# Graph attention on one core: value products of two key groups in one go, and a new order of a step's items

## The chip, the cores and the metric

The kernel runs on one core of a Trainium2 chip. The metric is the time of one execution in microseconds (us), lower is better. Times are medians of several runs; the profile is of one further execution.

## What is computed

Eight graphs of 1024 nodes with 128 features, four heads of 32 features each. Attention goes only along the edges of an adjacency matrix; then comes the output projection, a residual and a layer norm.

```python
Q = jnp.einsum('bnd,hde->bhne', x, Wq)      # K and V likewise
scores = jnp.einsum('bhne,bhme->bhnm', Q, K) / sqrt(32)
scores = jnp.where(adj[:, None] > 0, scores, -jnp.inf)
attn = softmax(scores, axis=-1)
heads = jnp.einsum('bhnm,bhme->bhne', attn, V)
x = layernorm(x + concat(heads) @ Wo.T + bo)
```

All arrays are 32-bit: x is (8, 1024, 128), adj is (8, 1024, 1024).

## The kernel before

**Steps and tiles.** The work is cut into 16 steps (0 to 15); a step is 512 query nodes of one graph, so two steps are one graph. A step has 32 score tiles: key block `mt` of 128 nodes (eight of them) times head `h` (four). Tile t is block t // 4, head t % 4. The four tiles of one key block are a *group*.

**A tile** is two matmuls of TensorE (PE) into one of three PSUM banks: the mask (L373, bf16) and keys times queries (L374). The query side carries in a 97th row the negative maximum of the query's row (the *shift row*). ScalarE (ACT) takes the exponential into `probs` (L461), a ring of four groups.

**Value products** (L383): for each group four matmuls with 32 output columns, one for each head, side by side in the array, into `heads_acc`. Each is two passes in the trace, so a group has eight records. Before, group g of a step follows tile 4g + 7, and group 7 follows tile 3 of the next step.

**Denominators.** The sum over keys is taken in three stages. GpSimd (POOL) adds the `probs` of four groups at a time to `prob_sums` (L260, six additions a step, called add 1, 2, 3, 5, 6, 7 here by their group). VectorE (DVE) adds the two halves (item `combine`, L560), which waits for the last addition of the step before. PE multiplies by ones (item `denoms`, L431, 32 output columns too), which waits for `combine`; so does POOL's add 1 of the step. ACT copies the result, DVE takes reciprocals (L568, four items `recip`), POOL divides (L341, item `divide`), PE projects (L439), DVE and POOL do the norm's statistics.

**Row maxima.** For the *next* step PE computes all scores again in the other layout (item `max`, L398: 16 jobs a step of two matmuls with 512 columns); DVE subtracts the mask and takes the maximum in one pass (L545). These go through `job`, two PSUM slots used in turn by every item of `JOBS`: `max`, `shift`, `q`, `k`, `v`, `denoms`, `project`. A job waits until the slot's last user has been read out. When all 16 are there, `shift` (L407) transposes them, ACT copies them, and SyncE (SP) writes the four shift rows by DMA (L304). Tile 0 of the next step waits for these rows.

**Queries, keys, values.** In the even steps 0 to 12 the next graph's products are made: `q`, `v`, `k` (L411, L418). ACT rounds q and k to a high part (L492), DVE subtracts to get the low part (L553, item `low`), and SP then copies them into the stacks with twelve DMAs each (L245). After `k` they lie in SP's queue ahead of the shift rows.

**Order.** `TABLE` says after which tile of a step each other item comes: `(10, ("denoms",))` is after tile 10. `order(s)` makes the list of one step from it, and leaves out what a step does not need. Every engine walks this same list and takes its own items, so an item's place is its place in the queue of each engine that it concerns; what is not on an engine does not move that engine. In the last step POOL's additions go to DVE, and `denoms`, `recip`, `divide` and `project` come five tiles later. Item `drain` is ACT's copy of `heads_acc` (L466) and POOL's addition of bias and residual, `res_bias` (L336). Item `pow` is POOL's part of the norm, L345 to L351, which it does just ahead of `res_bias`.

Of the kernel before, what the change touches and what calls it, by code (L numbers as in the profile page):

```python
# [18 lines left out]


TABLE = [
    (0, ("mask", 1, 2)), (0, ("mask_cols", 1, 0)), (0, ("max", 1, 1, 0)), (2, ("max", 1, 1, 1)),
    (2, ("max", 1, 1, 2)), (3, ("max", 1, 1, 3)), (3, ("drain",)), (4, ("q",)), (4, ("v",)), (4, ("mask_cols", 1, 1)),
    (4, ("copy", "q")), (6, ("low", "q")), (6, ("combine",)), (6, ("copy", "v")), (7, ("max", 1, 2, 0)),
    (10, ("mask", 1, 3)), (10, ("denoms",)), (10, ("max", 1, 2, 1)), (10, ("copy", "denoms")), (10, ("recip", 0)),
    (10, ("recip", 1)), (11, ("max", 1, 2, 2)), (12, ("mask_cols", 1, 2)), (12, ("recip", 2)), (12, ("k",)),
    (12, ("copy", "k")), (13, ("max", 1, 2, 3)), (15, ("low", "k")), (16, ("mask_cols", 1, 3)), (17, ("add", 1)),
    (17, ("max", 1, 3, 0)), (18, ("recip", 3)), (18, ("max", 1, 3, 1)), (18, ("add", 2)), (19, ("mask", 2, 0)),
    (21, ("max", 1, 3, 2)), (22, ("max", 1, 3, 3)), (22, ("add", 3)), (24, ("shift",)), (24, ("copy", "shift")),
    (26, ("divide",)), (26, ("max", 2, 0, 0)), (26, ("max", 2, 0, 1)), (27, ("norm", 2)), (27, ("add", 5)),  # L30
    (28, ("mask", 2, 1)), (28, ("max", 2, 0, 2)), (29, ("add", 6)), (29, ("project",)), (30, ("add", 7)),
    (30, ("max", 2, 0, 3)), (31, ("pow",)),
]


def build_kernel(nc, x, x_cols, adj, adj_cols, wq, wk, wv, wo_t, bo, out):
    B, N, E = x.shape
    H = wq.shape[1] // 32
# [5 lines left out]
    MT = N // P  # L44
    TILES = MT * H
    LAST = STEPS - 1
# [24 lines left out]
    def order(s):  # L71

        if s < 0:
            return BEFORE
        if s == STEPS:
            return AFTER
        after = {j: [] for j in range(TILES)}
        combine_at = next(j for j, item in TABLE if item == ("combine",))
        for j, item in TABLE:
            kind, arg = item[0], item[1] if len(item) > 1 else None  # L80
            if kind in ("q", "k", "v") or arg in ("q", "k", "v"):
                wanted = s % 2 == 0 and s < STEPS - 2
            elif kind in ("max", "mask"):
                wanted = s + arg < STEPS
            elif kind in ("mask_cols", "shift") or arg == "shift":
                wanted = s + 1 < STEPS
            elif kind == "norm":
                wanted = s >= 2
            else:
                wanted = s >= 1 or kind == "add"  # L90
            if kind == "add" and s == LAST:
                j, wanted = max(H * arg + H - 1, combine_at + 1), arg < MT - 1
            if s == LAST and (kind in ("denoms", "recip", "divide", "project") or arg == "denoms"):
                j = min(j + 5, TILES - 1)
            if wanted:
                after[j].append(item)
        items = []
        for j in range(TILES):
            items.append(("scores", j))
            if j % H == H - 1:  # L100
                g = j // H - 1
                if g >= 0:
                    items.append(("values", s, g))
                elif s >= 1:
                    items.append(("values", s - 1, MT - 1))
            items += after[j]
        return items

# [2 lines left out]
    for s in range(-1, STEPS + 1):  # L111
        of = {}
        for item in order(s):
            if item[0] in JOBS:
                of[item[0]] = n
            if item[0] == "max":
                max_job[s + item[1], item[2], item[3]] = n
            listed.append((s, item, of[item[1]] if item[0] in ("copy", "low") else n))
            n += item[0] in JOBS
# [9 lines left out]
    with ExitStack() as ctx:  # L129
        def sb(name, shape, dt):  # L130
            return ctx.enter_context(nc.sbuf_tensor(name, shape, dt))
# [15 lines left out]
        mask = sb("mask", [P, NB, N], BF16)  # L147
        adj_cols_in = sb("adj_cols_in", [P, 2, 2, HALF], I32)
        mask_cols = sb("mask_cols", [P, 2, MT, HALF], BF16)
# [9 lines left out]
        values = [sb(f"values{i}", [P, MT, P], F32) for i in range(2)]  # L159
# [8 lines left out]
        denoms = sb("denoms", [P, HALF], F32)  # L168
# [450 lines left out]
```

## Time and profile before

| | |
|---|---|
| median of 3 runs | 645.9 us (645.62 to 646.58) |
| the profiled execution, whole | 646.23 us |
| its span, first to last instruction | 644.4 us |
| PE busy | 611.0 us, 95% of the span |
| PE clock granted, mean of the span | 0.964 of full speed |
| step 5 (odd), tile 0 to tile 0 of step 6 | 34.14 us |
| step 6 (even, with q, v, k) | 39.32 us |
| start-up, to tile 0 of step 0 | 54.2 us |
| end, from the last denominators' products to the end of the span | 19.65 us |

In the rows below, times are us from the start of the span. A row of the timeline gives start, length, engine, line, operation, what is written and read, shapes, and the number of instructions merged in it; in brackets, the engine's idle time before it and what ended it. PE matmuls are pipelined: a row's length is no cost, the distance between starts is. PE clock 1.00 is 2.4 GHz.

### The profile page before, as it was taken

How to read it: one execution, taken by the hardware profiler on the slowest of the kernel's cores; microseconds unless marked ns; L12 is line 12 of the kernel's file. 1: busy time of each engine (PE TensorE's matmuls, PEld its weight loads, DVE VectorE, ACT ScalarE, POOL GpSimd, SP SyncE). 2: the span in 40 equal slices, each digit the busy share in tenths (PEclk: the TensorE clock that was granted, in tenths of full speed). 3: DMA queues.
4: the chain of work that ended last, by engine and by line, in shares of the span. 5: the costliest groups of instructions: out<-in, count | busy, mean ns of one | idle time of the engine just before them, and what ended most of it. 6: DMA issues, size and time to landing. Idle time of an engine off the chain costs nothing.

```text
span 644.4 us, 9376 instructions
## 1 busy us (share of the span) xinstructions
PE 611.0 (95%) x3033; PEld 278.4 (43%) x3088; DVE 460.5 (71%) x763; ACT 480.1 (74%) x793; POOL 488.5 (76%) x179
## 2 busy tenths in 40 slices
PE   4489999999999999999999999999999999999992
PEld 1236443544445353444445443544445453434331
DVE  1486568776877778777877779667887768786584
ACT  3225878778878888877878788887888787887762
POOL 5000888968898888968899788968989688999921
PEclk9558999999999999999999999999999999999997
DMA  8955864388545865478644774377654775340011
GB/s 265 234 173 179 210 186 156 123 219 222 165 131 174 216 183 180 126 210 197 200 152 149 217 209 149 117 231 188 199 178 136 220 193 174 101 129 2 17 33 34
DMA packets 58241, 105.94 MB, mean 164 GB/s; under 512 B 6096, under 2 KB 23376, under 8 KB 58192
## 3 DMA queue, kind: packets, MB, share of 16 engines
q1 hardware_dynamic: 57616, 103.77, 54.8%
q10 hardware_dynamic: 576, 1.57, 1.1%
q8 instruction: 24, 0.39, 0.2%
q14 instruction: 25, 0.20, 0.1%
HBM read 75.83 MB, written 4.19 MB: 124 GB/s over the span
## 4 chain that ended last, share of the span: by engine, by line
PE 91%; issue 2%; ACTq 2%; ACT 2%; DMA 1%; DVE 1%; POOL 0%; SPq 0%; POOLq 0%; DVEq 0%
PE scores L374 20%; PE job L398 20%; PE heads_acc L383 20%; PE scores L373 17%; PE job L411 5%; PE job L431 3%; PE job L418 3%; PE job L439 2%; ACTq L245 2%; PE job L407 1%; ACT y_norm L524 1%; DMA x_t<-x_cols 1%; DMA wk_sb<-wk 1%; DVE masked_scores L545 0%; ACT mask L501 0%
## 5 line engine op out<-in xcount | busy, mean ns | idle before, releaser
L545 DVE CUSTOM_DVE_ANT_0 masked_scores<-job,mask 128x1024 bf16<-128x1024 f32 x256 | 306.5, 1214 | 130.7 <-PE job L398 128.6
L461 ACT ACTIVATE probs<-scores 128x512 f32<-128x512 f32 x512 | 281.5, 598 | 105.5 <-PE scores L374 101.1
L260 POOL TENSOR_TENSOR prob_sums<-prob_sums,probs 128x2048 f32<-128x2048 f32 x60 | 274.9, 4582 | 10.5 <-ACT probs L461 2.7
L374 PE MATMUL scores<-q_stack,k_stack 97*128 97x512 f32 x512 | 278.9, 585 | 0.0
L260 POOL TENSOR_TENSOR prob_sums<-probs 128x2048 f32<-128x2048 f32 x30 | 137.2, 4574 | 116.5 <-ACT probs L461 100.4
L398 PE MATMUL job<-k_stack,q_stack 96*128 96x512 f32 x512 | 175.3, 434 | 14.3 <-DMA k_stack<-k_lo 10.8
L373 PE MATMUL scores<-mask_cols,minus_ident 128*128 128x512 bf16 x457 | 178.3, 390 | 0.3 <-ACT probs L461 0.3
L383 PE MATMUL heads_acc<-probs,values 128*32 128x512 f32 x1024 | 138.0, 604 | 0.0
L398 PEld LDWEIGHTS job<-k_stack,q_stack 96*128 96x128 f32 x512 | 93.6, 198 | 92.9 <-DVE row_max L545 35.0
L373 PEld LDWEIGHTS scores<-mask_cols,minus_ident 128*128 128x128 bf16 x512 | 49.6, 97 | 174.9 <-ACT probs L461 95.4
L374 PEld LDWEIGHTS scores<-q_stack,k_stack 97*128 97x128 f32 x512 | 102.8, 201 | 2.7 <-issue 2.3
L501 ACT ACTIVATE mask<-adj_in,masked 128x1024 bf16<-128x1024 int32 x64 | 73.6, 1152 | 22.5 <-issue 13.4
L510 ACT ACTIVATE mask_cols<-adj_cols_in,masked 128x1024 bf16<-128x1024 int32 x64 | 72.9, 1140 | 4.6 <-DMA adj_cols_in<-adj_cols 4.6
L568 DVE RECIPROCAL recips<-denoms 128x128 f32<-128x128 f32 x64 | 58.4, 934 | 4.1 <-ACT denoms L478 4.1
L560 DVE TENSOR_TENSOR prob_sums<-prob_sums 128x2048 f32<-128x2048 f32 x15 | 40.3, 2685 | 7.6 <-POOL prob_sums L260 6.8
L383 PEld LDWEIGHTS heads_acc<-probs,values 128*32 128x32 f32 x1024 | 20.6, 108 | 45.8 <-ACT probs L461 28.9
L524 ACT ACTIVATE y_norm<-y,offset,rstd 128x128 f32<-128x128 f32 x64 | 26.3, 485 | 1.5 <-POOL offset L351 1.5
L341 POOL TENSOR_TENSOR concat<-heads_sum,recips 128x512 f32<-128x512 f32 x15 | 21.1, 1408 | 7.7 <-DVE recips L568 7.7
L553 DVE TENSOR_TENSOR q_lo<-job,q_hi 128x1024 fp32r<-128x1024 f32 x8 | 9.8, 1224 | 23.8 <-ACT q_hi L492 23.8
L411 PE MATMUL job<-x_t,wq_sb 128*128 128x512 f32 x32 | 17.0, 658 | 5.8 <-DMA wk_sb<-wk 5.3
L336 POOL TENSOR_TENSOR res_bias<-x_res,bo_sb 128x512 f32<-128x512 f32 x16 | 22.5, 1408 | 0.0
L545 DVE DVE_READ_ACCUMULATOR2_ANT row_max<- 128x1 f32 x256 | 21.2, 83 | 0.0
(43 smaller groups left out, 290.1 us busy)
## 6 DMA issues: line engine op xcount, KB each, us to landing
adj_in<-adj SPq DMA_DIRECT2D x64, 512.0 KB, 3.5
adj_cols_in<-adj_cols SPq DMA_DIRECT2D x64, 512.0 KB, 4.5
q_stack<-q_hi SPq DMA_DIRECT2D x64, 128.0 KB, 2.8
k_stack<-k_hi SPq DMA_DIRECT2D x56, 128.0 KB, 2.4
x_t<-x_cols SPq DMA_DIRECT2D x8, 512.0 KB, 4.5
q_stack<-q_lo SPq DMA_DIRECT2D x32, 128.0 KB, 2.8
x_res<-x SPq DMA_DIRECT2D x16, 256.0 KB, 2.9
out<-y_norm SPq DMA_DIRECT2D x16, 256.0 KB, 2.3
```

The source lines that it names most:

```text
L260: ops.tensor_tensor(prob_sums[:, i].rearrange("p h n -> p (h n)"), before.rearrange("p h n -> p (h n)"), probs[:, g % RING].rearrange("p h ...
L373: nc.tensor.matmul(bank[:], minus_ident[:], mask_cols[:, s % 2, mt, :], start=True, stop=False)
L374: nc.tensor.matmul(bank[:], k_stack[par][:, h, mt * P:mt * P + P], q_stack[par][:, half, h, :], start=False, stop=True).then_inc(scores_re ...
L383: last = nc.tensor.matmul(heads_acc[DK * h:DK * h + DK, :], values[(at // 2) % 2][:, g, DK * h:DK * h + DK], probs[:, g % RING, h, :], sta ...
L398: last = nc.tensor.matmul(job[slot][:, i * HALF:i * HALF + HALF], q_t[0:SHIFT_ROW, to % 2, h, c * P:c * P + P], k_t[0:SHIFT_ROW, h, i * HA ...
L411: last = nc.tensor.matmul(job[slot][:, i * HALF:i * HALF + HALF], (wq_sb if kind == "q" else wk_sb)[:], x_t[:, i * HALF:i * HALF + HALF], ...
L461: nc.scalar.activation(probs[:, (t // H) % RING, t % H, :], scores[(s * TILES + t) % 3][:], ACT.Exp, scale=SCALE).then_inc(probs_ready, 1)
L501: nc.scalar.activation(mask[:, c, :], adj_in[:, c % 2, :], ACT.Relu, scale=-MASKED, bias=masked[:]).then_inc(masks_made, 1)
L510: nc.scalar.activation(mask_cols[:, to % 2, 2 * i:2 * i + 2, :], adj_cols_in[:, i % 2], ACT.Relu, scale=-MASKED, bias=masked[:]).then_inc( ...
L545: nc.vector.tensor_tensor_reduce(out=masked_scores[:, slot, :], in0=job[slot][:], in1=mask[:, c, :], scale=1.0, scalar=LOWEST, op0=ALU.sub ...
L560: nc.vector.tensor_tensor(prob_sums[:, 1].rearrange("p h n -> p (h n)"), prob_sums[:, 0].rearrange("p h n -> p (h n)"), prob_sums[:, 1].re ...
L568: nc.vector.reciprocal(recips[:, c * P:c * P + P], denoms[:, c * P:c * P + P]).then_inc(recips_ready, 1)
```

## The change

The list of a step is built differently: value products of two groups stand one behind the other, with no tile between them. Groups 0 and 1 follow tile 11, groups 2 and 3 tile 19, groups 4 and 5 tile 27, groups 6 and 7 tile 3 of the next step. In the last step group 6 follows tile 31 and group 7 stands in `AFTER`, as before. `TABLE` is new. No instruction is added or taken away.

```diff
-    (0, ("mask", 1, 2)), (0, ("mask_cols", 1, 0)), (0, ("max", 1, 1, 0)), (2, ("max", 1, 1, 1)),
-    (2, ("max", 1, 1, 2)), (3, ("max", 1, 1, 3)), (3, ("drain",)), (4, ("q",)), (4, ("v",)), (4, ("mask_cols", 1, 1)),
-    (4, ("copy", "q")), (6, ("low", "q")), (6, ("combine",)), (6, ("copy", "v")), (7, ("max", 1, 2, 0)),
-    (10, ("mask", 1, 3)), (10, ("denoms",)), (10, ("max", 1, 2, 1)), (10, ("copy", "denoms")), (10, ("recip", 0)),
-    (10, ("recip", 1)), (11, ("max", 1, 2, 2)), (12, ("mask_cols", 1, 2)), (12, ("recip", 2)), (12, ("k",)),
-    (12, ("copy", "k")), (13, ("max", 1, 2, 3)), (15, ("low", "k")), (16, ("mask_cols", 1, 3)), (17, ("add", 1)),
-    (17, ("max", 1, 3, 0)), (18, ("recip", 3)), (18, ("max", 1, 3, 1)), (18, ("add", 2)), (19, ("mask", 2, 0)),
-    (21, ("max", 1, 3, 2)), (22, ("max", 1, 3, 3)), (22, ("add", 3)), (24, ("shift",)), (24, ("copy", "shift")),
-    (26, ("divide",)), (26, ("max", 2, 0, 0)), (26, ("max", 2, 0, 1)), (27, ("norm", 2)), (27, ("add", 5)),
-    (28, ("mask", 2, 1)), (28, ("max", 2, 0, 2)), (29, ("add", 6)), (29, ("project",)), (30, ("add", 7)),
-    (30, ("max", 2, 0, 3)), (31, ("pow",)),
+    (0, ("max", 1, 1, 0)), (0, ("mask_cols", 1, 0)), (1, ("mask", 1, 2)), (1, ("mask", 1, 3)), (2, ("max", 1, 1, 1)),
+    (3, ("max", 1, 1, 2)), (3, ("max", 1, 1, 3)), (5, ("q",)), (5, ("copy", "q")), (6, ("v",)), (6, ("copy", "v")),
+    (7, ("drain",)), (7, ("combine",)), (8, ("low", "q")), (8, ("max", 1, 2, 0)), (9, ("denoms",)),
+    (9, ("copy", "denoms")), (10, ("recip", 0)), (10, ("mask", 2, 0)), (10, ("max", 1, 2, 1)), (10, ("add", 1)),
+    (10, ("recip", 1)), (11, ("mask_cols", 1, 1)), (11, ("max", 1, 2, 2)), (12, ("add", 2)), (13, ("recip", 2)),
+    (14, ("max", 1, 2, 3)), (15, ("recip", 3)), (16, ("mask_cols", 1, 2)), (17, ("max", 1, 3, 0)), (17, ("k",)),
+    (17, ("copy", "k")), (17, ("low", "k")), (18, ("mask_cols", 1, 3)), (18, ("max", 1, 3, 1)),
+    (19, ("max", 1, 3, 2)), (20, ("max", 1, 3, 3)), (22, ("divide",)), (22, ("add", 3)), (24, ("add", 5)),
+    (24, ("shift",)), (24, ("add", 6)), (24, ("copy", "shift")), (25, ("add", 7)), (25, ("norm", 2)),
+    (26, ("max", 2, 0, 0)), (26, ("project",)), (27, ("mask", 2, 1)), (27, ("max", 2, 0, 1)), (29, ("max", 2, 0, 2)),
+    (31, ("max", 2, 0, 3)), (31, ("pow",)),
...
-            if j % H == H - 1:
-                g = j // H - 1
-                if g >= 0:
-                    items.append(("values", s, g))
-                elif s >= 1:
-                    items.append(("values", s - 1, MT - 1))
+
+            g = j // H - 1
+            if j % (2 * H) == H - 1 and g >= 0:
+                items += [("values", s, g - 1), ("values", s, g)]
+            elif j == H - 1 and s >= 1:
+                items += [("values", s - 1, MT - 2), ("values", s - 1, MT - 1)]
+            elif j == TILES - 1 and s == LAST:
+                items.append(("values", s, g))
             items += after[j]
```

## Rows read from the trace of the kernel before

**Rows 1.** The page: busy time by engine, and the chain by engine.
```profile
PE 611.0 (95%) x3033; PEld 278.4 (43%) x3088; DVE 460.5 (71%) x763; ACT 480.1 (74%) x793; POOL 488.5 (76%) x179
...
PE 91%; issue 2%; ACTq 2%; ACT 2%; DMA 1%; DVE 1%; POOL 0%; SPq 0%; POOLq 0%; DVEq 0%
```
**Rows 2.** Windows: step 5, step 6 and step 14, busy us of each engine.
```profile
238.42:272.56 34.14, 34.14 (x182) 15.21 (x182) 27.24 (x47) 28.29 (x48) 31.17 (x11) 1.00 0.43 139
272.56:311.88 39.32, 39.32 (x205) 18.74 (x206) 28.96 (x49) 31.45 (x51) 31.55 (x12) 1.00 0.79 216
566.36:598.62 32.26, 32.26 (x175) 13.70 (x174) 22.30 (x40) 26.02 (x45) 31.52 (x12) 1.00 0.18 60
```
**Rows 3.** Timeline of PE in step 15: a lone group, then a group beside `denoms`.
```profile
606.45 1.06 PE L383 MATMUL heads_acc<-probs,values 128*32 128x512 f32 x8
607.45 0.39 PE L373 MATMUL scores<-mask_cols,minus_ident 128*128 128x512 bf16 x1
...
608.85 0.39 PE L373 MATMUL scores<-mask_cols,minus_ident 128*128 128x512 bf16 x1
...
609.40 1.07 PE L383 MATMUL heads_acc<-probs,values 128*32 128x512 f32 x8
610.29 1.04 PE L431 MATMUL job<-prob_sums,ones 128*32 128x512 f32 x8
611.26 0.39 PE L373 MATMUL scores<-mask_cols,minus_ident 128*128 128x512 bf16 x1
```
**Rows 4.** Groups of PE by line and shape: the value products.
```profile
L383 PE MATMUL heads_acc<-probs,values 128*32 128x512 f32 x1024 | 138.0, 604 | 0.0
```
**Rows 5.** Timelines of PE and DVE, step 5: `max` after a visit, `combine`, `denoms`.
```profile
242.90 0.73 PE L398 MATMUL job<-k_stack,q_stack 96*128 96x512 f32 x2
...
248.49 1.07 PE L431 MATMUL job<-prob_sums,ones 128*32 128x512 f32 x8
...
243.68 1.23 DVE L545 CUSTOM_DVE_ANT_0 masked_scores<-job,mask 128x1024 bf16<-128x1024 f32 x1 [0.38 <-PE job L398]
...
244.83 3.25 DVE L560 TENSOR_TENSOR prob_sums<-prob_sums 128x2048 f32<-128x2048 f32 x1
```
**Rows 6.** Timeline of POOL, step 5: after add 7, `res_bias`, add 1.
```profile
243.06 0.23 POOL L345 TENSOR_SCALAR var_eps<-moments 128x4 f32<-128x4 f32 x1
...
244.64 1.28 POOL L336 TENSOR_TENSOR res_bias<-x_res,bo_sb 128x512 f32<-128x512 f32 x1
248.22 4.58 POOL L260 TENSOR_TENSOR prob_sums<-probs 128x2048 f32<-128x2048 f32 x1 [2.29 <-DVE prob_sums L560]
```
**Rows 7.** Timelines of DVE and POOL, step 14: `combine` and `res_bias`.
```profile
572.77 2.29 DVE L560 TENSOR_TENSOR prob_sums<-prob_sums 128x2048 f32<-128x2048 f32 x1
...
572.83 3.37 POOL L336 TENSOR_TENSOR res_bias<-x_res,bo_sb 128x512 f32<-128x512 f32 x1
```
**Rows 8.** Timelines of PE, DVE and POOL, step 6: q, k and add 5.
```profile
278.10 1.88 PE L411 MATMUL job<-x_t,wq_sb 128*128 128x512 f32 x4
...
290.29 1.88 PE L411 MATMUL job<-x_t,wk_sb 128*128 128x512 f32 x4
...
281.07 1.22 DVE L553 TENSOR_TENSOR q_lo<-job,q_hi 128x1024 fp32r<-128x1024 f32 x1 [2.00 <-ACT q_hi L492]
...
302.53 4.57 POOL L260 TENSOR_TENSOR prob_sums<-probs 128x2048 f32<-128x2048 f32 x1 [1.93 <-ACT probs L461]
```
**Rows 9.** Timeline of SP, steps 4 and 6, and the landing of the stack copies (L245).
```profile
222.05 1.20 SPq L245 DMA_DIRECT2D k_stack<-k_hi  x2
...
231.03 2.53 SPq L304 DMA_DIRECT2D q_stack<-shift_t  x4
...
295.52 1.20 SPq L245 DMA_DIRECT2D k_stack<-k_hi  x2
...
305.20 2.53 SPq L304 DMA_DIRECT2D q_stack<-shift_t  x4
...
DMA to landing us min/median/max: 2.3/2.5/7.8
```

## The prediction

> **What bounds the kernel now.** I read the page first: PE is busy 95% of the span and 91% of the chain that ended last is PE [rows 1]. Busy PE is not PE at its peak, so the next view is the windows of single steps: PE is busy through all of steps 5, 6 and 14 (34.14, 39.32 and 32.26 us) at full clock (2.4 GHz), while POOL is busy 31.2 to 31.6 us of each [rows 2]. So PE's own stream of products sets the time, and POOL stands close behind it in the short steps (the odd ones, and 14). The timeline of PE then gives the price of each product as the distance from start to start.
>
> **What the joined products save.** A lone group: from the last tile to the group 0.55 us (608.85 to 609.40), from the group to the next tile 1.00 us (606.45 to 607.45), less one tile of 0.47 (607.45 to 608.85 is three), makes 1.09 us [rows 3]. Two neighbours with 32 columns: 608.85 to 611.26 is 2.41 us, less 0.47, makes 1.94 us, that is 0.86 for the second [rows 3]. So a visit to the narrow form costs 0.23 us beside its products. All 1024 value matmuls run alike, eight records a group, 128 groups [rows 4]. Counting visits in the two lists: 142 before, 80 after (`denoms` after tile 10 becomes `denoms` after tile 9: it stays alone, in step 15 it even loses its neighbour, and no `denoms` gains one). 62 x 0.23 = **14.3 us saved**. The row is of two products into different banks; two groups into the same bank are not in the trace. I bound a second group between 0.86 and 1.09 us and take 0.86, since a group's own two passes already go to one bank.
> The Trainium skill (TensorEngine Tiling, Key Properties) says that changing the tiling mode drains the engine; it gives no price, the row gives 0.23 us for both changes together.
> PE also loses small waits: the sum of all joints at their quickest is 0.26 us a step below what steps 5 and 6 took, mostly second `max` jobs waiting for their slot (the new order has one such pair a step where there were three) and jobs right after a visit, which cost 0.1 more. Together the joints of an odd step come to 32.9 us (34.14 before) and of an even one to 38.0 (39.32).
>
> **What the new order adds.** Each of these is a wait of PE, which nothing hides, since PE has no slack.
>
> *denoms against combine, short steps.* In step 5 `combine` starts 6.41 us after tile 0 (244.83 - 238.42), and `denoms` is at 10.07 (248.49), 0.4 us behind its end [rows 5]. After the change both `max` jobs 1,1,2 and 1,1,3 come behind the double visit at tile 3: the first starts on PE at 2.34 (tile 3, one job earlier than before) + 0.52 + 1.86 = 4.7 us. DVE takes it 0.78 later (242.90 to 243.68) and each maximum occupies it for 1.15 (243.68 to 244.83) [rows 5]: `combine` can start at 4.7 + 0.78 + 2 x 1.15 = 7.8 us and ends, undisturbed at 2.29 us [rows 7], at 10.1. PE reaches `denoms` at 10.07 less one tile (0.47), one visit (0.23) and some 0.3 of costlier joints = 9.1 us. **A wait of 1.1 us**, with 0.1 for the semaphore. Behind it on PE stands everything, and POOL's add 1 too.
> *combine against res_bias.* Both read SBUF twice. In step 5 `res_bias` began 0.19 us before `combine` and `combine` took 3.25 us [rows 5, 6]; in step 14 it began 0.06 after, and it took 3.37 us itself, `combine` 2.29 [rows 7]. Who starts first blocks the other. The end of add 7 to `res_bias` is 1.6 us [rows 6]. Add 5 starts 1.3 us after tile 23, in step 6 9.35 us ahead of the next tile 0 (302.53 to 311.88) [rows 2, 8]; after the change one group and one visit fewer lie behind tile 23, 1.32 us, so 8.0 ahead. Three additions of 4.72 us (248.22 + 4.58 and the gap to the next) end 6.0 us after tile 0, `res_bias` begins at 7.5, just ahead of `combine` at 7.8, and holds it to 8.8: it ends at 10.9. Only a step whose tile 0 was itself late by over 0.3 us escapes that.
> The Trainium skill (SBUF — State Buffer, section "SBUF: two separate sides") calls the shared port pair an exclusive lock, for a DVE operation with two SBUF inputs against a GpSimd one that reads SBUF; both orders in the trace agree.
> *low q, even steps.* It now stands behind `combine` (it was ahead of it: 281.07, with its rounding done 0.04 us before) [rows 8]. The q products start at 6.8 us, 0.14 late for their slot; the low part cannot start before `combine` ends at 10.9, takes 1.22, and frees the slot at 12.3, where PE wants it for `max` 1,2,0 at 11.7. **0.14 + 0.6 us.** `denoms` comes later there and waits for nothing.
> *shift rows, even steps with k.* From the start of the products to the low part's end takes 4.2 us where DVE is free, as for q (278.10 to 281.07 + 1.22); then SP issues the twelve copies of k [rows 8, 9]. The shift rows were issued 9.0 us after the first copy in step 4 (222.05 to 231.03) and 9.7 in step 6 (295.52 to 305.20); one mask load of about 0.6 us (as each of the four, 2.53 / 4) no longer stands between them [rows 9]. The last of the four is issued 1.9 later and lands, if like a stack copy, 2.3 us or more after that (median 2.5) [rows 9]. From the start of k: 4.2 + (8.4 to 9.1) + 1.9 + (2.3 to 2.5, or more) = 16.8 to 17.7 or more. From k to the next tile 0 PE had 21.6 us (290.29 to 311.88) [rows 2, 8]; k moves behind five tiles, two `max` jobs and a group, with two visits joined, 4.8 us: 16.8 are left. **A wait of 0 to 1.9 us; I take 1.0,** since k's copies now also follow a later load of `adj_cols`. It makes the next step's tile 0 late, which frees `combine` there from `res_bias`. If it is absent, the odd step pays 0.9 at `denoms` instead: the two nearly cancel.
> The Trainium skill (DMA: Bandwidth & Descriptors, section "Anatomy of one DMA") gives about 2.0 us as fixed cost of a DMA, on the GpSimd path; with it in place of 2.5 this wait would be 0.5 shorter, 3.5 us over the kernel by seven steps, half of that given back at `denoms`.
> *Covered.* The ring of `probs`: group 0 is now read 1.5 visits later, but its slot is wanted only at tile 16 and add 1 ends near 14.9, 1.8 us before. `divide`, now ahead of add 3 on POOL, waits for the fourth reciprocal, which I estimate at the time when POOL has done add 2, near 20 us. ACT's two masks after tile 1 fill the time in which PE is in its visit. Should POOL slip by over 1.8 us, tile 16 pays what is over.
>
> **Sum, against the profiled execution (646.2 us; the median of the runs is 0.3 below).** Odd steps 1 to 13: 32.9 + 1.1 = 34.0, 0.15 faster each, -1.0. Even steps 2 to 12: 38.0 + 0.7 + 1.0 = 39.8, 0.5 slower each, +3.0. Step 0 has no `combine`, joins three pairs (-0.7) and hands group 6 on (-1.1), and pays for q and the shift rows (+1.1): -0.7. Step 14 follows a step that was not late (30.9 in joints, wait 2.0, before 32.26 [rows 2]): +0.7. Step 15 takes a group more, with two visits fewer: 0. Start-up and end do not change. Total +2.0, 648.2, or **648.0 us** by the median. Nearly all of the 14.3 us comes back as waits of PE on DVE and SP.
>
> **The rivals.**
> *The gain stays (22%).* The waits come out half as long, since my walk takes the latest end of each chain: for it speaks that PE never waits in the windows [rows 2]; against it that `combine` cannot start before the two maxima behind the double visit. The waits sum to 7 x 1.1 + 6 x 1.7 + 1.1 + 2.0 = 21 us; half of them gone is 637.5 us, all gone 627.
> *Slower (20%): the shift rows land late.* Place: tile 0 of the seven steps behind a k. The twelve copies and the rows share SP's queue with mask loads of 512 KB, and a stack copy took up to 7.8 us [rows 9]. From a landing of 18.7 us after k's start (1.9 of wait), each pays 0.9 us more than I took, +6.3, 654 us; it begins to cost once they land later than 16.8 us after k.
> *It does not do what it says (3%).* The double groups do not run as one visit, because the second waits for the first one's bank: +14.3, 662 us.
> *The forecast (55%)*: 643 to 652 us, its own range from the bounds of the shift rows (-7 to +6, half of it returned at `denoms`).
>
> **Range and chances.** 639 to 655 us: down to near the first rival, up past the second. About 0.2% (1.3 us) is what a measurement can tell from no change, so same is 644.6 to 647.2. Faster: the first rival and the lower edge of the forecast, 0.27. Same: the middle part of the forecast, 0.23. Slower: 0.50.
>
> **What will show it.** Right: 63 places with sixteen value records and 1.86 us to the next tile; `denoms` in odd steps starting within 0.2 us of the end of `combine`, some 10.2 us after tile 0; PE waits at L373 for the shift rows behind steps 0 to 12; `max` 1,2,0 waiting for `q_lo`; odd steps near 34.0, even ones near 39.8. Wrong: `denoms` at 9.1 us with `combine` done, or steps of 32.9 and 38.0 us.

## The result, and the profile after

| | before | after |
|---|---|---|
| median of the runs | 645.8 us (645.6 to 646.6) | 654.2 us (652.2 to 657.2) |
| ratio, 95% interval | | 1.0127 (1.0110 to 1.0144) |
| the profiled execution, whole / span | 646.2 / 644.4 us | 657.2 / 655.3 us |
| PE clock granted, mean of the span | 0.964 | 0.951 |

The change makes the kernel 1.3% slower. Runs of it differ by five microseconds, and their mean clock goes with their time: 0.951 at 657.2 us, 0.955 at 654.9, 0.956 at 653.5, 0.959 at 652.2. The profiled one is the slowest of them, so its bookkeeping below is of 10.9 us and not of 8.4.

The page of the kernel after, which answers to [rows 1], and its row of PE clocks:

```profile
PE 605.4 (92%) x3088; PEld 288.4 (44%) x3088; DVE 467.2 (71%) x763; ACT 478.2 (73%) x793; POOL 486.9 (74%) x179
PEclk9559999999899998999999998999999998999996
...
PE 74%; DVE 13%; issue 6%; POOL 2%; ACTq 2%; ACT 2%; DMA 1%; SPq 0%; DVEq 0%; POOLq 0%
```

PE is busy for less time, as intended, and the end comes later. DVE has gone from 1% to 13% of the chain that ended last: PE now waits for it. And the clock row has an 8 in four places where all was 9 before.

Windows of steps 5, 6, 7 and 14, and of a stretch inside step 5 (the rows of 5, 6 and 14 answer to [rows 2]; 7 stands beside 5); the columns are span, then busy us of PE, PEld, DVE, ACT, POOL, then clock, DMA share and GB/s:

```profile
238.19:274.80 36.61, 34.74 (x183) 16.16 (x182) 27.41 (x46) 28.15 (x49) 31.38 (x12) 0.95 0.49 151
274.80:313.70 38.90, 38.65 (x206) 19.15 (x206) 29.78 (x48) 31.31 (x52) 31.38 (x12) 1.00 0.71 197
313.70:348.74 35.04, 33.17 (x183) 15.74 (x182) 27.28 (x46) 28.15 (x49) 31.37 (x12) 1.00 0.50 159
575.22:608.27 33.05, 31.18 (x175) 14.30 (x174) 23.58 (x40) 25.57 (x46) 29.38 (x12) 1.00 0.16 49
249.32:252.73 3.41, 3.41 (x12) 1.09 (x12) 1.82 (x3) 1.15 (x3) 3.41 (x1) 0.50 0.01 3
```

Even steps got shorter (38.90 for 39.32), odd ones longer, and of the odd ones there are two kinds: step 7 at 35.04, and step 5 at 36.61 with 3.4 us in which the granted clock was 0.50, that is 1.2 GHz. PE timeline of step 5 (tile 0 at 238.19), then the waits of PE over the whole kernel (us in total, times, longest):

```profile
241.05 1.92 PE L385 MATMUL heads_acc<-probs,values 128*32 128x512 f32 x16
242.90 1.20 PE L400 MATMUL job<-k_stack,q_stack 96*128 96x512 f32 x4
...
249.25 1.91 PE L433 MATMUL job<-prob_sums,ones 128*32 128x512 f32 x8 [1.87 <-DVE prob_sums L562]
251.10 0.61 PE L375 MATMUL scores<-mask_cols,minus_ident 128*128 128x512 bf16 x1
251.14 0.99 PE L376 MATMUL scores<-q_stack,k_stack 97*128 97x512 f32 x1
```
```profile
PE job L433 <- DVE prob_sums L562: 14.2, 8, 1.9
```

The first two rows are the joined visit: sixteen records, and 1.85 us to the next product. The third is `denoms`: it stood for 1.87 us, and its eight records then took 1.91 us where they took 1.07 [rows 5], since the clock had fallen; tile and scores behind it are slow as well. There are eight such waits: 1.11 us in step 1, and 1.87 in each of the steps 3, 5, 7, 9, 11, 13 and 14. Of these seven, five were followed by a slow clock; those of steps 7 and 14 were not. What `denoms` waited for, from the timelines of POOL and DVE in the same step:

```profile
245.66 1.29 POOL L338 TENSOR_TENSOR res_bias<-x_res,bo_sb 128x512 f32<-128x512 f32 x1
249.25 4.56 POOL L262 TENSOR_TENSOR prob_sums<-probs 128x2048 f32<-128x2048 f32 x1 [2.29 <-DVE prob_sums L562]
```
```profile
243.66 1.23 DVE L547 CUSTOM_DVE_ANT_0 masked_scores<-job,mask 128x1024 bf16<-128x1024 f32 x1 [1.74 <-PE job L400]
...
245.96 3.15 DVE L562 TENSOR_TENSOR prob_sums<-prob_sums 128x2048 f32<-128x2048 f32 x1
...
251.83 0.95 DVE L570 RECIPROCAL recips<-denoms 128x128 f32<-128x128 f32 x1 [1.59 <-ACT denoms L480]
```

DVE stood 1.74 us for the jobs behind the double visit, so `combine` came 7.77 us after tile 0. `res_bias` had begun 0.3 us before it, and `combine` took 3.15 us for 2.29.

Where 10.9 us of span came from, by the steps of both traces (in each, from tile 0 to the next tile 0): start-up -0.7; step 0 -1.3; the odd steps without their slow clock +5.5 (+0.14 in step 1, 0.9 in each of six); the slow clock in steps 3, 5, 9, 11 and 13, 1.55 us each (36.6 less 35.04), +7.8; even steps 2 to 12, 0.4 each, -2.5; step 14 +0.8; step 15, to the end of the span, +1.2 (45.8 to 47.1). The slow clock of one step costs 1.55 us wherever it comes, so the other runs, with clocks of 0.955 to 0.959 and 2 to 5 us less, are estimated to have had two to four such steps; they were not profiled.

### The profile page after: what moved, and what is told of

Same layout as the page of the kernel before. It is cut to its first block, busy times and chain, and to the rows that moved or that the text cites. A ratio compares the mean times of both kernels' runs of the same rounds, so it can differ in the third digit from the quotient of the medians.

```text
span 655.3 us, 9431 instructions
## 1 busy us (share of the span) xinstructions
PE 605.4 (92%) x3088; PEld 288.4 (44%) x3088; DVE 467.2 (71%) x763; ACT 478.2 (73%) x793; POOL 486.9 (74%) x179
## 4 chain that ended last, share of the span: by engine, by line
PE 74%; DVE 13%; issue 6%; POOL 2%; ACTq 2%; ACT 2%; DMA 1%; SPq 0%; DVEq 0%; POOLq 0%
PE job L400 19%; PE heads_acc L385 17%; PE scores L375 14%; PE scores L376 14%; DVE prob_sums L562 7%; PE job L433 3%; PE job L413 3%; DVE masked_scores L547 3%; POOL prob_sums L262 2%; ACTq L247 2%; PE job L441 2%; DVE prob_sums L262 2%; PE job L409 1%; DVE q_lo L555 1%; PE job L420 1%
## 5 line engine op out<-in xcount | busy, mean ns | idle before, releaser
L376 PE MATMUL scores<-q_stack,k_stack 97*128 97x512 f32 x512 | 275.4, 592 | 0.0
L375 PE MATMUL scores<-mask_cols,minus_ident 128*128 128x512 bf16 x512 | 201.6, 394 | 1.1 <-ACT probs L463 1.1
L400 PE MATMUL job<-k_stack,q_stack 96*128 96x512 f32 x512 | 177.5, 436 | 16.2 <-DMA k_stack<-k_lo 11.3
L400 PEld LDWEIGHTS job<-k_stack,q_stack 96*128 96x128 f32 x512 | 95.7, 201 | 92.7 <-issue 54.9
L385 PE MATMUL heads_acc<-probs,values 128*32 128x512 f32 x1024 | 125.1, 599 | 0.0
L570 DVE RECIPROCAL recips<-denoms 128x128 f32<-128x128 f32 x64 | 60.5, 947 | 18.5 <-ACT denoms L480 18.5
L385 PEld LDWEIGHTS heads_acc<-probs,values 128*32 128x32 f32 x1024 | 27.1, 109 | 61.9 <-issue 43.0
L562 DVE TENSOR_TENSOR prob_sums<-prob_sums 128x2048 f32<-128x2048 f32 x15 | 45.6, 3038 | 8.9 <-POOL prob_sums L262 8.9
L433 PE MATMUL job<-prob_sums,ones 128*32 128x512 f32 x136 | 23.3, 686 | 14.7 <-DVE prob_sums L562 14.2
L480 ACT COPY denoms<-job 128x512 f32<-128x512 f32 x16 | 9.4, 587 | 25.2 <-PE job L433 25.2
L413 PE MATMUL job<-x_t,wq_sb 128*128 128x512 f32 x32 | 17.6, 675 | 5.3 <-DMA wk_sb<-wk 5.3
```

What stands on the lines that cost most here:

```text
L375: nc.tensor.matmul(bank[:], minus_ident[:], mask_cols[:, s % 2, mt, :], start=True, stop=False)
L376: nc.tensor.matmul(bank[:], k_stack[par][:, h, mt * P:mt * P + P], q_stack[par][:, half, h, :], start=False, stop=True).then_inc(scores_re ...
L385: last = nc.tensor.matmul(heads_acc[DK * h:DK * h + DK, :], values[(at // 2) % 2][:, g, DK * h:DK * h + DK], probs[:, g % RING, h, :], sta ...
L400: last = nc.tensor.matmul(job[slot][:, i * HALF:i * HALF + HALF], q_t[0:SHIFT_ROW, to % 2, h, c * P:c * P + P], k_t[0:SHIFT_ROW, h, i * HA ...
L433: last = nc.tensor.matmul(job[slot][DK * h:DK * h + DK, 0:HALF], ones[:], summand[:, h, :], start=(i == 0), stop=(i == len(summands) - 1))
L562: nc.vector.tensor_tensor(prob_sums[:, 1].rearrange("p h n -> p (h n)"), prob_sums[:, 0].rearrange("p h n -> p (h n)"), prob_sums[:, 1].re ...
```

## The experiments

All times are medians beside runs of the kernel before on the same chip (645.8 to 646.2 us). Lines of the kernels are shifted by up to four against the kernel before.

| kernel | time, us | ratio to before (95%) |
|---|---|---|
| e1, joined visits in the old order | 670.6 | 1.0389 (1.0373 to 1.0404) |
| e2, new order with lone visits | 677.5 | 1.0484 (1.0467 to 1.0502) |
| e3, after, with idle products ahead of `denoms` | 651.3 | 1.0090 (1.0075 to 1.0105) |
| e4, after, `denoms` behind the next visit | 647.7 | 1.0029 (1.0017 to 1.0041) |
| e5, e1 with a later `drain` | 671.0 | 1.0390 (1.0374 to 1.0405) |
| e6, e4 with later reciprocals | 648.9 | 1.0055 (1.0033 to 1.0077) |
| e7, after, `res_bias` behind add 7 | 641.4 | 0.9935 (0.9915 to 0.9954) |
| e8, after, `max` 1,1,2 a tile earlier | 649.2 | 1.0051 (1.0034 to 1.0068) |
| e9, e7 with `denoms` just ahead of the next visit | 646.5 | 1.0008 (0.9999 to 1.0018) |
| e10, e1 with a later `shift` | 666.4 | 1.0315 (1.0300 to 1.0330) |
| e11, before, `res_bias` behind add 7 | 646.1 | 0.9994 (0.9984 to 1.0003) |
| e12, e7 with `denoms` a tile later | 639.4 | 0.9903 (0.9884 to 0.9921) |

### The two halves alone

**e1** has the old `TABLE` and only the new rule for `values`.

> The old order of a step with the new rule for the value products alone (groups in pairs). My theory: 62 visits to the narrow form fewer at 0.23 us give 14.3 us, and in this order nothing takes it back: the first of the two maxima stays ahead of the double visit, so combine can start near 7.3 us after tile 0 and res_bias comes just behind it, while denoms is reached at 9.8. 632 us (629 to 636), no dip of the granted clock between start-up and end. Rival A, joining groups gives little in itself: 643 to 646. Rival B, PE now runs ahead of POOL and DVE in the short steps and waits there instead: 638 to 643, with waits of PE on VectorE in the odd steps.

**e2** has the new `TABLE` and the old rule.

```diff
-            g = j // H - 1
-            if j % (2 * H) == H - 1 and g >= 0:
-                items += [("values", s, g - 1), ("values", s, g)]
...
+            if j % H == H - 1:
+                g = j // H - 1
+                if g >= 0:
+                    items.append(("values", s, g))
```

> The new order with the old rule (each group alone). My theory: the new order in itself puts combine only 0.6 us too late for denoms, since the products of one group lie between tile 3 and the maxima and one group lies behind tile 7: odd steps 34.2 to 34.8, no dip of the clock, 648 us (645 to 652). Rival, the order alone is what costs: the wait of 2 us and the dips of the granted clock are there too, 662 to 668 us (654 plus the 14 us of the joined visits).

Measured: 670.6 and 677.5 us, both far above either whole kernel and above every range that had been given. The odd steps of e1 took 35.7 us, its even ones 41.3. PE stands in it in small waits of 0.3 to 0.7 us, four a step (1.8 us together in step 5, 2.2 in step 6): a second `max` job whose slot DVE had not read, one or two tiles where ACT was late, in even steps the low part of k, and `shift`. PE in step 5 of e1, at tile 24:

```profile
271.65 0.59 PE L376 MATMUL scores<-q_stack,k_stack 97*128 97x512 f32 x1
272.93 0.60 PE L409 MATMUL job<-ident,row_max 128*4 128x128 f32 x4 [0.69 <-DVE row_max L547]
```

`shift` needs the last maximum, which DVE finished late because the jobs for it had come in bursts behind double visits. In e2 PE stands at tile 7 for something that the forecast had not looked at: 1.9 us in the even steps from 2 to 12, 1.36 in the odd steps and 14. PE and ACT of e2 in step 4:

```profile
216.75 0.58 PE L374 MATMUL scores<-q_stack,k_stack 97*128 97x512 f32 x1
219.22 1.30 PE L383 MATMUL heads_acc<-probs,values 128*32 128x512 f32 x8 [1.90 <-ACT probs L461]
```
```profile
216.92 1.01 ACT L485 COPY values<-job 128x1024 f32<-128x1024 f32 x1 [0.73 <-PE job L418]
218.05 0.60 ACT L461 ACTIVATE probs<-scores 128x512 f32<-128x512 f32 x1
218.54 0.58 ACT L466 COPY heads_sum<-heads_acc 128x512 f32<-128x512 f32 x1
```

The row names `probs`, which had been ready; what came last was the copy of `heads_acc` at 218.54 + 0.58, since the new order has `drain` behind tile 7 and the lone group 0 follows that same tile. With joined visits group 0 comes at tile 11 and the wait cannot occur. Each half alone loses more than both together: rule and list have to fit each other, and the list of before fits lone visits.

**e5** asks whether ACT's copy of `heads_acc` is what holds e1 (17.6 us of ACT's waits), by moving `drain` from tile 3 to tile 7. **e10** asks the same of `shift`.

```diff
-    (3, ("drain",))
+    (7, ("drain",))
```
```diff
-    (24, ("shift",)), (24, ("copy", "shift"))
+    (26, ("shift",)), (26, ("copy", "shift"))
```

> The old order with joined groups (670.6 us) and one item moved: drain from tile 3 to tile 7. The trace of the joined groups in the old order has ACT waiting 17.6 us, once a step, to copy heads_acc, because the copy now stands right behind a visit of two groups. Theory: this stops the exponentials behind it and PE pays some 1.0 us a step at tiles 7 to 9 and 15 (DVE's late maxima and the shift item at tile 24 pay the other 1.5, and stay). 655 us (652 to 660). Rival: the copy is hidden, and only DVE's queue makes the joined groups dear in the old order: 669 to 671.

> The old order with joined groups (670.6 us), and the shift item with its copy two tiles later (26 instead of 24). In the trace of the joined groups PE stands 0.8 us a step ahead of shift, since the last two maxima are not out of DVE yet: the visit that stood between them and shift has moved. Theory: the old order put its maxima and its shift where a visit gave DVE time; each place must move with the visits. This one is worth 15 x 0.8 = 12 us: 659 us (657 to 663). Rival: DVE is late as a whole and the wait only moves on: 668 to 671.

e5 changed nothing (671.0): the same waits of PE stood in the same places, so that theory falls; a long wait of ACT was idle time that cost nothing. e10 took away the wait at `shift` in every step and gained 4.2 us, not the 11.7 us that the waits there summed to: 1.4 of them lie in the start-up, and 0.3 us a step came back at the next `max` job, which then stood for ACT's copy of `shift`. So neither the forecast of 12 us nor its rival of none was right. The rest of e1's loss is many small waits, and no run took them apart further.

### The stand at `denoms` and the clock

**e3** gives PE something to do while it waits: eight bf16 products into the unused half of the slot, in the odd steps and 14. They are not read.

```diff
+                    if s < STEPS and (s % 2 == 1 or s == STEPS - 2):
+                        for i in range(8):
+                            nc.tensor.matmul(job[slot][:, HALF:N], minus_ident[:], mask_cols[:, s % 2, MT - 1, :],
+                                             start=True, stop=True)
```

> The new kernel, and in the short steps (odd ones and 14) PE does eight bf16 products of 512 columns into the unused half of the slot ahead of its wait for combine (some 1.7 us of work whose result nobody reads). My theory: the granted clock falls to 1.2 GHz for 3.4 us in five of seven odd steps because PE stands still for 2 us, and each dip costs 1.5 us. With the filler PE still reaches denoms at about 11.1 us, but no dip comes: odd steps 35.0 each, 647 us (645 to 649). Rival, the dips have another reason or cost nothing: 654 us as before, dips still there. If the filler itself is in the way: above 654.

Measured: 651.3 us, 2.9 faster than after, with more work in it. In step 15, which has no such wait, the filler cost 1.2 us (47.1 us from tile 0 to the end became 48.3). PE of step 5, and its window:

```profile
246.12 1.90 PE L425 MATMUL job<-mask_cols,minus_ident 128*128 128x512 bf16 x8
248.00 1.07 PE L437 MATMUL job<-prob_sums,ones 128*32 128x512 f32 x8
```
```profile
237.08:271.94 34.86, 34.86 (x186) 16.44 (x190) 27.16 (x46) 28.00 (x49) 31.25 (x12) 1.00 0.51 162
```

`denoms` started no earlier in the step (10.9 us in this one, 11.1 in the other short steps but step 1), but it ran at full speed, and no odd step had a stretch at 1.2 GHz. So the falls of the clock came from PE standing still, and were a loss of their own beside the stand: a step that has both loses 1.87 + 1.55 = 3.4 us.

**e7** takes away the holder of `combine`: POOL does `res_bias` straight behind add 7, ahead of the three operations of `pow`, so that it is over when `combine` starts.

```diff
-                if item[0] == "drain":
-                    pool.wait_ge(res_loaded, 16 * s)
+                drained_step = s + 1 if item == ("add", MT - 1) and s < LAST else s
+                if (item == ("add", MT - 1) and s < LAST) or (item[0] == "drain" and s == STEPS):
+                    pool.wait_ge(res_loaded, 16 * drained_step)
...
-                    pool.wait_ge(moments_ready, NB * (s - 1))
+                    pool.wait_ge(moments_ready, NB * (drained_step - 1))
```

> The new kernel with POOL's res_bias moved ahead of the norm's three small operations, right behind add 7, so that it ends near 7.2 us after tile 0 and cannot hold combine, which starts at 7.8. Theory: combine takes 2.3 us instead of 3.15, PE stands for 1.1 us instead of 2.0 at denoms, and that is short enough for the clock to stay up: odd steps 34.2, no dip, 643 us (640 to 646). Rival one: res_bias is not what stretches combine (or the small operations hold it too): combine still 3.1 us, 654 us. Rival two: the wait is 1.1 us and the clock dips all the same: 650 us.

Measured: 641.4 us, 12.8 below after and 0.65% faster than before. DVE, POOL and PE of step 5 (tile 0 at 235.10), and its window:

```profile
242.86 2.29 DVE L563 TENSOR_TENSOR prob_sums<-prob_sums 128x2048 f32<-128x2048 f32 x1
```
```profile
241.01 1.28 POOL L339 TENSOR_TENSOR res_bias<-x_res,bo_sb 128x512 f32<-128x512 f32 x1
242.25 0.23 POOL L348 TENSOR_SCALAR var_eps<-moments 128x4 f32<-128x4 f32 x1
242.56 1.04 POOL L351 TENSOR_TENSOR rstd<-var_eps,minus_half 128x4 f32<-128x4 f32 x1
243.68 1.53 POOL L354 TENSOR_TENSOR offset<-minus_mean,rstd 128x4 f32<-128x4 f32 x1
```
```profile
245.30 1.06 PE L434 MATMUL job<-prob_sums,ones 128*32 128x512 f32 x8 [1.01 <-DVE prob_sums L563]
```
```profile
235.10:269.23 34.13, 33.12 (x179) 15.73 (x182) 26.41 (x46) 28.15 (x49) 32.73 (x12) 1.00 0.53 160
```

`combine` starts at the same 7.77 us after tile 0, takes 2.29 us and not 3.15, and `denoms` comes at 10.20. The stand is 1.0 us, the clock of this execution stays at 2.4 GHz between start-up and end, and the odd step takes 34.13 us. 0.86 us less of `combine` thus brought 2.5 us in a step that had lost its clock, and 0.9 in step 7, which had not. The even steps, where `combine` had been held too, went from 38.9 to 38.4 to 38.7. The profiled execution is one of the two quick ones (640.7 us, clock 0.962); another took 643.2 at 0.957, so a fall of the clock in a run that was not profiled is not excluded.

**e11** makes the same edit in the kernel before.

> The old kernel with POOL's res_bias right behind add 7, the edit that gained 10 us and more on the new kernel. Theory: in the odd steps combine shrinks from 3.25 to 2.3 us here too, but PE comes to denoms only 0.4 us after even the long one ends, so nothing is gained: 645.9 us (645 to 647). Rival: PE gains by it here too, through add 1 coming 0.9 us earlier and POOL lagging less: below 644.

There too `combine` became 0.95 us quicker (8.71 us after tile 0 for 9.66), and the time did not move: 0.9994 (0.9984 to 1.0003), odd steps 34.13 and even ones 39.33 as before. In the old list `denoms` stands at 10.1 us, behind either end.

**e8** tries to win the race the other way, with `combine` earlier.

```diff
-    (3, ("max", 1, 1, 2))
+    (2, ("max", 1, 1, 2))
```

> The new kernel with one of the two maxima behind the double visit at tile 3 put back ahead of it (after tile 2, as in the old order). Theory: combine starts near 7.25 us after tile 0 instead of 7.8, ahead of res_bias at 7.5, so it is not held and ends at 9.6; PE stands 0.5 us at denoms in the short steps instead of 2.0, and no dip comes: odd steps 33.5, 636 us (633 to 641). Rival: the maximum that now waits for its slot ahead of the visit costs what the other wait gives back: 645 to 650.

Measured: 649.2 us. The race was still lost in every short step, in most of them by hundredths. POOL and DVE of step 7 (tile 0 at 310.69), then PE:

```profile
318.16 1.29 POOL L338 TENSOR_TENSOR res_bias<-x_res,bo_sb 128x512 f32<-128x512 f32 x1
```
```profile
318.18 3.41 DVE L562 TENSOR_TENSOR prob_sums<-prob_sums 128x2048 f32<-128x2048 f32 x1
```
```profile
321.74 1.07 PE L433 MATMUL job<-prob_sums,ones 128*32 128x512 f32 x8 [1.46 <-DVE prob_sums L562]
```

`res_bias` began 0.02 us ahead and `combine` took 3.41 us; the odd steps from 7 on stayed at 35.0, step 3 took 34.8 and step 5 34.5. The 5 us came mainly from the clock instead: PE had lost some 0.4 us earlier, at the two `max` jobs that now stood in a row, the stand at `denoms` was 1.46 us and not 1.87, and no step had a stretch at 1.2 GHz.

### Other places for `denoms`

**e4** moves `denoms` behind the visit at tile 11, **e6** also moves the reciprocals behind the maxima, **e9** puts `denoms` straight ahead of that visit (so that they share the narrow form) on top of e7, and **e12** puts it one tile later on top of e7. e6 and e9 also have `divide` behind add 3 (after tiles 24 and 23) and `project` after tile 28. The cores of the edits:

```diff
-    (9, ("denoms",)), (9, ("copy", "denoms")), (10, ("recip", 0)), (10, ("recip", 1)), (13, ("recip", 2)), (15, ("recip", 3))
+e4  (11, ("denoms",)), (11, ("copy", "denoms")), (12, ("recip", 0)), (13, ("recip", 1)), (14, ("recip", 2)), (15, ("recip", 3))
+e6  (11, ("denoms",)), (11, ("copy", "denoms")), (15, ("recip", 0)), (18, ("recip", 1)), (20, ("recip", 2)), (20, ("recip", 3))
+e9  (11, ("denoms",)), (11, ("copy", "denoms")), (11, ("recip", 0)), (12, ("recip", 1)), (15, ("recip", 2)), (18, ("recip", 3))
+e12 (10, ("denoms",)), (10, ("copy", "denoms")), (10, ("recip", 0)), (10, ("recip", 1)), (13, ("recip", 2)), (15, ("recip", 3))
```

> The new kernel with denoms and its copy moved from tile 9 to tile 11, right behind the value products of groups 0 and 1 (the reciprocals one to two tiles later). My theory: denoms is reached near 12.3 us, after combine has ended at 10.9, so the wait of 2 us in each short step goes, with it the dips of the clock, and 14 visits more are joined at 0.23: 654.2 - 15 - 8 - 3 = 628, I say 630 us (626 to 634), odd steps 32.7. Rival, POOL's loop in the short steps (six additions, the division, and the wait for combine, 34.4 us) sets their length: odd steps 34.4, 642 to 645 us.

> denoms behind the value products (647.7 us) with the four reciprocals spread over tiles 15 to 20, the division behind add 3 and project at tile 28. In the trace of that kernel PE still loses 0.6 us at tile 18 of an odd step and 1.1 us ahead of k in an even one, both waiting for a slot that DVE frees late because reciprocals stand ahead of maxima in its queue. Theory: these go, 14 x 0.8 = 11 us, I say 638 us (634 to 642). Rival, the lateness is only passed on (project and the division come later, add 5 waits for the division): 646 to 650.

> The version with res_bias first (641.4 us), and denoms moved from tile 9 to directly ahead of the double visit at tile 11, so that three groups of narrow products run in one visit; the reciprocals follow at tiles 11, 12, 15 and 18, the division behind add 3, project at tile 28. Theory: denoms is reached near 10.5 us, after combine has ended at 10.05, so the last stand of 1.1 us in each short step goes (8 us), 14 visits more are joined (3 us), and the later division costs nothing: 632 us (629 to 637), odd steps 33.0. Rival: DVE's queue (reciprocals ahead of maxima) or project waiting for the division passes the time on: 638 to 645.

> The version with res_bias first (641.4 us) and denoms with its copy one tile later, after tile 10 and still ahead of the maximum there. Theory: combine ends at 10.05 us and denoms can start at 10.2 in a short step; a tile of 0.47 us moves into the stand of 1.1 us, nothing behind it in DVE's queue changes its order. 8 short steps x 0.47 = 3.8 us: 637.6 us (636 to 640), PE stands 0.65 us there. Rival: the reciprocals come later by as much and the maxima behind them pass it on (as with denoms directly ahead of the double visit, 646.5): 641 to 645.

e4: `denoms` no longer waits (12.3 us after tile 0), odd steps are 33.8, and there is no slow stretch. But even steps went from 38.9 to 39.8. DVE did three reciprocals in a row (2.57 us) ahead of a maximum, and PE stood for the slot of that maximum. DVE and PE of e4, step 6:

```profile
290.27 2.57 DVE L571 RECIPROCAL recips<-denoms 128x128 f32<-128x128 f32 x3
292.75 1.16 DVE L548 CUSTOM_DVE_ANT_0 masked_scores<-job,mask 128x1024 bf16<-128x1024 f32 x1
```
```profile
292.39 0.64 PE L401 MATMUL job<-k_stack,q_stack 96*128 96x512 f32 x2
293.98 1.98 PE L414 MATMUL job<-x_t,wk_sb 128*128 128x512 f32 x4 [0.95 <-DVE row_max L548]
```

e6 (648.9) passed the lateness on: the wait at k is gone, but PE stood 0.31 us at the first `max` job of a step and up to 0.35 at `shift`, even steps were 39.6, and the last step, where nothing follows that could hide `recip`, `divide` and `project`, took 5 us more, with a stand of 2.81 us at `project` and a slow clock behind it. Its ten runs lie between 646.2 and 654.2 us. e9 (646.5) is 5 us slower than e7. PE and DVE of e9 in step 5:

```profile
249.55 1.07 PE L435 MATMUL job<-prob_sums,ones 128*32 128x512 f32 x8 [0.65 <-DVE row_max L549]
250.44 1.90 PE L387 MATMUL heads_acc<-probs,values 128*32 128x512 f32 x16
```
```profile
246.07 2.29 DVE L564 TENSOR_TENSOR prob_sums<-prob_sums 128x2048 f32<-128x2048 f32 x1
248.27 1.22 DVE L549 CUSTOM_DVE_ANT_0 masked_scores<-job,mask 128x1024 bf16<-128x1024 f32 x1
```

The narrow form is shared (0.89 us from `denoms` to the group), but `denoms` now needs a slot whose maximum DVE takes only behind `combine`, to 249.49. That leaves 0.65 us of the stand of 1.0; the odd steps are as long as e7's, and the 5 us lie in the even steps, 39.5 us for 38.4 to 38.7. The waits of PE in e9 over the whole kernel show where: DVE's maxima come late for `denoms`, for the first `max` job of a step (0.32 us in step 5, as much or a little less in eleven others) and, in each even step from 2 to 12, for `shift` (0.35 us). The rest of the first and the last row lies in the start-up and step 0, where e7 has it too; behind step 0 e7 has no such waits.

```profile
PE job L402 <- DVE row_max L549: 9.0, 20, 3.5
PE job L435 <- DVE row_max L549: 5.2, 8, 0.7
PE job L411 <- DVE row_max L549: 3.5, 7, 1.4
```

e12 has `denoms` ahead of the next `max` job, so that it needs the slot of an earlier one:

```profile
244.75 1.06 PE L434 MATMUL job<-prob_sums,ones 128*32 128x512 f32 x8 [0.54 <-DVE prob_sums L563]
```

Its stand is half of e7's, odd steps take 33.84 us, even ones 38.6 to 38.8: 639.4 us, the fastest kernel of this case, 1.0% below before. It came out in its range, but an odd step gained 0.3 us on e7 and not 0.47.

## Why the prediction was right or wrong

It gave 648.0 us and 639 to 655, and slower as the likeliest sign (0.50). The median is 654.2: inside, close to the top, on the side named. Its steps:

- **Joined visits, 14.3 us, and the small waits beside them.** The visit is as forecast, in all 63 places: 0.88 us from the first group to the second (0.86 taken), 1.85 to the next product (1.86). The sums of the joints were too low: PE is busy 33.17 us of step 7, where 32.9 had been put, and 38.65 of step 6, for 38.0 (some 0.1 of that is a wait inside a record). Against 34.14 and 39.32 before, the odd step saves 1.0 us and not 1.2, the even one 0.7 and not 1.3, some 6 us less over the kernel. One premise of it is wrong: the list of before has two pairs of neighbouring `max` jobs in a step, not three. Of the rival that the second group waits for the first one's bank the trace shows nothing.
- **`denoms` against `combine`.** Right to tenths: `combine` at 7.77 us after tile 0 (7.8), `res_bias` at 7.47 (7.5), the end of `combine` at 10.9 (10.9, for a tile 0 that is not late), `denoms` 0.15 us behind it. e7 confirms that the lock costs 0.86 us of it. Only step 1 escaped (10.33).
- **Low part of q.** `max` 1,2,0 starts some 0.4 us late for it, for 0.6: sized too high by 0.2, no more.
- **Shift rows, 1.0 us in seven steps: wrong.** This wait of PE did not occur, and with it went the relief that it gave to `combine` in the odd steps. SP's queue in step 6 of after:

```profile
300.93 1.20 SPq L247 DMA_DIRECT2D k_stack<-k_hi  x2
...
308.74 0.59 SPq L247 DMA_DIRECT2D k_stack<-k_lo  x1
309.37 0.59 SPq L300 DMA_DIRECT2D adj_cols_in<-adj_cols  x1
310.00 2.51 SPq L306 DMA_DIRECT2D q_stack<-shift_t  x4
```

  k's first copy was issued 26.13 us after tile 0 (26.1 forecast) and the shift rows 9.1 later (8.4 to 9.1 forecast). The tile 0 that needs them ran at 313.70; its weight load had waited 0.28 us for the rows, beside running products, and PE did not stand. From the start of the four issues that is 3.7 us, where I had 1.9 to the last issue and 2.3 to 2.5 for its landing, 4.2 to 4.4: the term that failed is the landing, taken from a copy of 128 KB for a row of 2 KB. In step 5 of e8 PE did stand for the rows. SP and PE there:

```profile
233.62 2.52 SPq L306 DMA_DIRECT2D q_stack<-shift_t  x4
```
```profile
237.21 0.39 PE L375 MATMUL scores<-mask_cols,minus_ident 128*128 128x512 bf16 x1 [0.28 <-DMA q_stack<-shift_t]
```

  That is 3.6 us from the first issue and, since the last one starts 1.95 us behind the first, 1.6 from there, 0.7 to 0.9 less than I took. The even steps are 38.9 and not 39.8 (1.0 and some 0.3 less for the two waits, 0.5 more for the joints; -5.3 us over six), and the odd ones 35.0 and not 34.0 (+6 over six), 0.8 of it the longer stand at `denoms` and 0.2 the joints: as the prediction said, the two nearly cancel. Without its slow clock the profiled execution would have taken 657.2 less 7.8, 649.4 us; that this lies only 1.2 from 648.2 is in part luck, since joints too low and waits too high made up for each other.
- **The clock: not foreseen.** This is the gap between forecast and result. The sum said that a wait costs its length. In five odd steps it cost 1.55 us more, 7.8 us in the profiled execution, which is all but 1 of the 9 us between 648.2 and 657.2. e3 shows it by filling the stand; e7 and e8, where it is shorter, agree. The trace of before has no stand of that length between start-up and end, so no row there gave this price; a term for it belonged into the bounds of each long wait of PE. The second rival gave 654 us for another cause, so its number hit and its mechanism is false.
- **Ends.** Step 0 came out at -1.3 (-0.7 forecast), partly by the wait for the shift rows that is missing; step 14 at +0.8 (+0.7); start-up at -0.7 and step 15 at +1.2 (both 0 forecast). The start-up is scatter of the executions: e11, which has the start-up of before, took 53.1 us for it where before took 54.2. Step 15 was not looked into.
- **The first rival**, that half of the waits are not there (637.5 us), did not come true in this kernel. One item's place on POOL and one's on PE bring it near: 641.4 us in e7, 639.4 in e12.

Shown by runs: that the stand at `denoms` makes the clock fall, that `res_bias` lengthens `combine` and with it the stand, and that each half of the change alone is slower. Argued only: how the loss of e1 is divided among its small waits, that the copy of `heads_acc` is what e2 stands for (no run moved it there), and that the reciprocals alone make e4's even steps longer. Not settled: why steps 7 and 14 kept their clock after a stand like the others'.

## What to carry to other kernels

Where every engine walks one hand-made list, a rule that bunches the work of one engine has to be planned together with the list: here each alone cost some 4 to 5%, both together 1.3%, and both with two items put elsewhere gained 1.0%. Before costing a saving on the bound engine, follow the bunch on the next one: the jobs behind a double visit reach DVE late, and what stands behind them (`combine`) sets the next wait. Price a new stand of TensorE above its length if it is as long as the 1.9 us here, and look at the clock's row first when runs of one kernel scatter more than they did.

## What the runs showed of the hardware that I had not expected

- After five of seven stands of 1.87 us at `denoms` (2.45 from the start of the last tile's scores to the start of `denoms`) the granted clock was 0.50 for 3.41 us, each time costing 1.55 us. After the single stands of 1.46 us (e8), 1.36 us (e2) and 1.0 us (e7) it was not in the profiled executions. In e2 it was after five of six stands of 1.90 us for ACT, in e6 after one of 2.81 us. Whether the clock falls after a stand of 1.9 us differs from step to step, and with it the runs of after scatter by 5 us, those of e3 by 0.7.
- The race for SBUF between DVE and POOL is decided by 0.02 us (e8), and it holds small operations too: in e7 `offset`, four elements a partition, took 1.53 us beside `combine` and ended with it, where it takes 0.20 us at the end of the kernel. `rstd`, which had begun 0.3 us before `combine` and took 1.04 us, did not hold that: `combine` took 2.29.
- Four DMAs of 2 KB that follow twelve copies of 128 KB were there 3.6 us after the start of the first issue (e8, step 5), 2.5 of which are the four issues themselves.
